# A fused vision-tower kernel on Trainium2: the first product of a step, its silu and the GpSimd product are issued one step ahead of the second product

### What is the reference?

```python
# x: (128, 12, 224, 224); D = 192, INTER = 128, 8 experts, top 2 of them
pooled = x.reshape(Bb, Cc, n, K, n, K).sum(axis=(3, 5))          # 16 x 16 patches
h = einsum('bcij,ce->bije', pooled, channel_weights).reshape(Bb, 196, 192)
h = h + attn(layernorm(h))        # 64 query tokens over 132 key tokens, projection
x2 = layernorm(h).reshape(-1, D)
weights, indices = _gate(x2, gate_weight, gate_bias)             # per token: 2 of 8 experts
cw = zeros((T, E)).at[arange(T)[:, None], indices].add(weights)
h1 = einsum('td,eid->tei', x2, w1)
h3 = einsum('td,eid->tei', x2, w3)
y = einsum('tei,edi,te->td', silu(h1) * h3, w2, cw)              # all 8 experts, weighted
z = silu(x2 @ sw1.T) * (x2 @ sw3.T) @ sw2.T                      # the shared expert
out = h + y + z
```

### What does the change do?

On TensorE, a step now begins with the first product of the next step, behind a wait for the silu of the step before; then come the wait for the h product of two steps earlier, the second product of this step, the second layer of two steps earlier, and the items. On ScalarE the silu of the next step stands ahead of the items of this one, and waits for the reader of its silu buffer instead of for the h product. On GpSimd the product of the next step stands ahead of the items of this one. One of each is issued ahead of the first group, and none ahead past the last. VectorE's and the DMA queue's lists are not touched.

```diff
@@ GpSimd
-            def ffn_pool(g, left):
+            def ffn_pool(g, left, last=False):
                 for step in range(STEPS):
-                    scale(g, step)
+                    if step + 1 < STEPS:
+                        scale(g, step + 1)
+                    elif not last:
+                        scale(g.plus(1), 0)
                     step_pool(g, step, left)
@@ ScalarE
+            def silu_act(g, step):
+
+                c, e = divmod(step, EX)
+                n = CHUNKS[c][2]
+                act.wait_ge(h1_ready, g.at(STEPS, step + 1))
+                back, before = (g, step - 2) if step >= 2 else (g.minus(1), step - 2 + STEPS)
+                if back.k is not None or back.off >= 0:
+                    if before % EX == NE:
+                        act.wait_ge(h_done, back.at(STEPS, before + 1))
+                    else:
+                        act.wait_ge(scaled, back.at(CW_USES, before // EX * NE + before % EX + 1))
+                nc.scalar.activation(silu[(g.par + step) % 2][:, 0:n], h_ps(g, step, 0)[:, 0:n], ACT.Silu)\
+                  .then_inc(silu_done, 1)
+
-            def ffn_act(g, left):
+            def ffn_act(g, left, last=False):
                 for step in range(STEPS):
                     c, e = divmod(step, EX)
-                    n = CHUNKS[c][2]
-                    act.wait_ge(h1_ready, g.at(STEPS, step + 1))
-                    wait(act, h_done, g.at(STEPS, step - 1))
-                    p = (g.par + step) % 2
-                    nc.scalar.activation(silu[p][:, 0:n], h_ps(g, step, 0)[:, 0:n], ACT.Silu).then_inc(silu_done, 1)
+                    if step + 1 < STEPS:
+                        silu_act(g, step + 1)
+                    elif not last:
+                        silu_act(g.plus(1), 0)
                     if e == 1 and 0 < c <= QCH:
                         evacuate(g, c - 1)
                     step_act(g, step, left)
@@ TensorE
+            def layer1(g, step, k):
+
+                c, e = divmod(step, EX)
+                query, col, n = CHUNKS[c]
+                o = h_ps(g, step, k)
+                w = (k * EX + e) * INTER
+                if query:
...
+                else:
+                    last = mm(o[:, 0:n], Wx[:, w:w + INTER], X2T[:, col:col + n], start=True, stop=True)
+                last.then_inc(h1_ready if k == 0 else h3_ready, 1)
+
-            def ffn_pe(g, left, first=False):
+            def ffn_pe(g, left, first=False, last=False):
                 for step in range(STEPS):
-                    c, e = divmod(step, EX)
-                    query, col, n = CHUNKS[c]
+                    if step + 1 < STEPS:
+                        wait(pe, silu_done, g.at(STEPS, step))
+                        layer1(g, step + 1, 0)
+                    elif not last:
+                        wait(pe, silu_done, g.at(STEPS, step))
+                        layer1(g.plus(1), 0, 0)
                     wait(pe, h_done, g.at(STEPS, step - 1))
-                    for k, o in ((0, h_ps(g, step, 0)), (1, h_ps(g, step, 1))):
-                        if k == 1 and step >= 2:
-                            layer2(g, step - 2)
-                        elif k == 1 and not first:
-                            layer2(g.minus(1), step - 2 + STEPS)
...
-                        last.then_inc(h1_ready if k == 0 else h3_ready, 1)
+                    layer1(g, step, 1)
+                    if step >= 2:
+                        layer2(g, step - 2)
+                    elif not first:
+                        layer2(g.minus(1), step - 2 + STEPS)
                     step_pe(g, step, left)
@@ each of the three, around the groups
+            layer1(G(None, 0), 0, 0)
             ffn_pe(G(None, 0), 2, True)
...
-            ffn_pe(G(None, 7), 0)
+            ffn_pe(G(None, 7), 0, last=True)
```

More of the change, by code:

```diff
@@ L764, in _ @@
                 step_pool(G(None, -1), step, 2)
+            scale(G(None, 0), 0)
             ffn_pool(G(None, 0), 2)
@@ L770, in _ @@
             ffn_pool(G(None, 6), 1)
-            ffn_pool(G(None, 7), 0)
+            ffn_pool(G(None, 7), 0, last=True)
         @block.scalar
@@ L912, in _ @@
                 step_act(G(None, -1), step, 2)
+            silu_act(G(None, 0), 0)
             ffn_act(G(None, 0), 2)
@@ L918, in _ @@
             ffn_act(G(None, 6), 1)
-            ffn_act(G(None, 7), 0)
+            ffn_act(G(None, 7), 0, last=True)
         @block.vector
@@ L1493, in layer2 @@
                 last.then_inc(l2_step, 1)
-            def ffn_pe(g, left, first=False):
-                for step in range(STEPS):
-                    c, e = divmod(step, EX)
-                    query, col, n = CHUNKS[c]
-                    wait(pe, h_done, g.at(STEPS, step - 1))
-                    for k, o in ((0, h_ps(g, step, 0)), (1, h_ps(g, step, 1))):
-                        if k == 1 and step >= 2:
-                            layer2(g, step - 2)
-                        elif k == 1 and not first:
-                            layer2(g.minus(1), step - 2 + STEPS)
[L1505 to L1511, removed]
-                        last.then_inc(h1_ready if k == 0 else h3_ready, 1)
+            def layer1(g, step, k):
[4 more added lines that the diff above has]
+                if query:
+                    w, at = slice(w, w + INTER), slice(col, col + n)
+                    last = products(o[:, 0:n], [WT0h[:, w], WT0l[:, w], WT0h[:, w], WT1s[:, w], WT1s[:, w]],
+                                    [x0h[:, at], x0h[:, at], x0l[:, at], x1h[:, at], x1l[:, at]])
+                else:
+                    last = mm(o[:, 0:n], Wx[:, w:w + INTER], X2T[:, col:col + n], start=True, stop=True)
+                last.then_inc(h1_ready if k == 0 else h3_ready, 1)
```

### Where does the old version spend its time?

One profiled execution on the slowest core, in us unless ns is written; L12 is line 12 of the kernel. 1 busy time (PEld: TensorE's weight loads), 2 busy tenths in 40 slices (PEclk: granted clock), 3 DMA queues, 4 the chain that ended last, 5 costly groups with the idle time before them and its releaser, 6 DMA issues.

```text
span 1931.4 us, 29969 instructions
## 1 busy us (share of the span) xinstructions
PE 1563.9 (81%) x9094; PEld 1222.1 (63%) x9094; DVE 1123.9 (58%) x2060; ACT 879.8 (46%) x2809; POOL 759.0 (39%) x761
## 2 busy tenths in 40 slices
PE   2612787998789887988779988898879988898897
PEld 1201664886558765777558765687658765787676
DVE  5847475566647665466646675476657675254521
ACT  2333644556435644536435654356535554234321
POOL 4336234523363234523354242633354233633332
PEclk9855798999889998999989998899999999999999
DMA  9887676667557786676657787667667684223230
GB/s 342 355 325 305 246 262 238 233 261 281 212 211 263 275 284 210 239 268 240 234 197 276 253 283 252 211 253 288 234 212 275 256 291 128 65 61 96 78 98 24
DMA packets 127672, 440.11 MB, mean 228 GB/s; under 512 B 14221, under 2 KB 80930, under 8 KB 105998
## 3 DMA queue, kind: packets, MB, share of 16 engines
q1 hardware_dynamic: 126390, 436.79, 63.4%
q10 hardware_dynamic: 1112, 1.30, 0.3%
HBM read 413.86 MB, written 20.07 MB: 225 GB/s over the span
## 4 chain that ended last, share of the span: by engine, by line
PE 31%; issue 31%; POOL 17%; DVE 9%; DMA 5%; ACT 4%; SPq 1%; POOLq 0%; ACTq 0%; DVEq 0%
PE bank L1491 12%; POOL ffn L752 11%; PE bank L1335 10%; DVE pooled L942 3%; POOL stat L707 3%; DMA xt<-in_x 2%; PE bank L1511 2%; DVE ffn L1248 1%; DMA ffn<-cw_rows 1%; PE bank L1403 1%; ACT xt L797 1%; ACT L905 1%; POOL SPT L686 1%; ACT ffn L905 1%; PE bank L1390 1%
## 5 line engine op out<-in xcount | busy, mean ns | idle before, releaser
L752 POOL TENSOR_TENSOR ffn<-ffn 128x384 f32<-128x384 f32 (+2 forms) x448 | 508.4, 1137 | 1000.7 <-ACT ffn L905 988.3
L1491 PE MATMUL bank<-W2T,ffn 128*128 128x192 f32 (+1 forms) x3600 | 744.6, 346 | 19.9 <-DVE stage L1229 11.4
L1248 DVE TENSOR_TENSOR ffn<-bank,ffn 128x384 f32<-128x384 f32 (+2 forms) x504 | 312.5, 621 | 665.8 <-POOL ffn L752 419.2
L1491 PEld LDWEIGHTS bank<-W2T,ffn 128*128 128x128 f32 (+1 forms) x3600 | 640.3, 201 | 81.3 <-issue 19.5
L905 ACT ACTIVATE ffn<-bank 128x384 f32<-128x384 f32 (+2 forms) x504 | 272.9, 543 | 442.6 <-PE bank L1511 251.9
L942 DVE TENSOR_REDUCE pooled<-xt 128x3 f32<-128x768 f32 (+2 forms) x375 | 448.1, 1196 | 20.5 <-DMA xt<-in_x 19.8
L797 ACT ACTIVATE xt<-xt 128x256 f32<-128x256 f32 x809 | 329.6, 414 | 86.8 <-DMA xt<-in_x 79.2
L1511 PE MATMUL bank<-X2T,Wx 126*128 126x384 bf16 (+2 forms) x720 | 249.2, 363 | 94.8 <-DVE ffn L1248 89.4
L1511 PEld LDWEIGHTS bank<-X2T,Wx 126*128 126x128 bf16 x720 | 69.7, 100 | 162.4 <-DVE ffn L1248 121.5
L1335 PE MATMUL bank<-x0h,WT0h 128*128 128x512 f32 x288 | 143.3, 498 | 23.0 <-DVE ffn L1248 23.0
L797 ACT ACTIVATION_READ_ACCUMULATOR xt<-xt 128x1 f32 x809 | 158.6, 196 | 0.0
(11 more groups left out here) (234 smaller groups left out, 1731.7 us busy)
## 6 DMA issues: line engine op xcount, KB each, us to landing
xt<-in_x SPq DMA_DIRECT2D x168, 1792.0 KB, 7.5
ffn<-cw_rows SPq DMA_DIRECT2D x192, 256.0 KB, 5.5
ffn<-cw_rows SPq DMA_DIRECT2D x192, 192.0 KB, 7.0
out<-stage SPq DMA_DIRECT2D x192, 96.0 KB
ffn<-cw_rows SPq DMA_DIRECT2D x64, 224.0 KB, 7.3
h2q<-Msb SPq DMA_DIRECT2D x64, 54.0 KB
ffn<-in_L_ffn_w SPq DMA_DIRECT2D x2, 768.0 KB
attw<-in_L_ffn_w SPq DMA_DIRECT2D x1, 512.0 KB
```

The source lines that it names most:

```text
L752: nc.gpsimd.tensor_tensor(out=cwb[slot][:, 0:n], in0=silu[(g.par + step) % 2][:, 0:n], in1=cwb[slot][:, 0:n], op=ALU.mult).then_inc(scaled, 1)
L1248: v.tensor_tensor(out=h[step % HR][:, 0:n], in0=h_ps(g, step, 1)[:, 0:n], in1=(silu[p] if e == NE else cwb[(c * NE + e) % CW_RING])[:, 0:n ...
L1491: last = mm(o, h[step % HR][:, 128 * t:128 * t + m], W2T[:, e, :], start=(e == 0 and t % 2 == 0), stop=(e == NE), skip_group_check=True)
```

### How fast was the old version?

| | before |
|---|---|
| median of 3 runs | 1929.23 us (1926.97 to 1930.57) |
| profiled execution, its own time | 1933.19 us |
| its span in the trace | 1931.4 us |
| mean granted TensorE clock | 0.919 |
| PE busy | 1563.9 us (81%) |
| PEld (weight loads) busy | 1222.1 us (63%) |
| DVE busy | 1123.9 us (58%) |
| ACT busy | 879.8 us (46%) |
| POOL busy | 759.0 us (39%) |

### What was predicted before the run?

The prediction took TensorE to bound the kernel, losing 117.8 us mostly to waits for the h product. It summed 23 + 32 = 55 us, plus 10 us each for other waits and clock, to 75 us less: 1,858 us, range 1,810 to 1,905.

### What happened to the run time?

Run time went down by 6.8%.

The changed kernel takes 1799.56 us (median of 4 runs, 1794.41 to 1801.92) against 1929.9 us before (4 runs, 1926.97 to 1930.74): 0.9324 of the time, 95% interval 0.9301 to 0.9346, or 130.3 us less. The profiled execution has a span of 1792.6 us against 1931.4 us, 138.8 us less.

The account below looks back on a forecast made before the run.

Parts of the forecast that it names:

- the clock's term: On TensorE in the loop: granted clock of 0.91 to 0.97 drops behind pauses; fewer pauses were to save 10 us.
- the key steps' term: TensorE's waits for the h product ahead of the key products, 95 us: about a third, 32 us, counted as gain.
- the price of the chain: First product, silu, GpSimd product, VectorE product for 512 columns: 0.38 + 0.60 + 1.27 + 0.69 = 2.94 us without hand-offs.
- Query steps: TensorE's waits for the h product ahead of the query products: 23 us, to go nearly whole.
- the gate steps: Steps where VectorE runs without pause: 0.94 us pooling, 0.69 or less product, about 1 us gate work; no lead changes that.
- TensorE's other waits: TensorE's waits for VectorE's and ScalarE's items: shrink where VectorE gets to its items earlier, 10 us less.
- The other side: Late weight rows on GpSimd and early silu on ScalarE cost 0.2 us in each of 504 steps: about 1,945 us; slower, chance 0.08.
- The second product's place: On TensorE: the second product, which VectorE's product waits for, now stands before the eight second-layer matmuls (1.46 us); no gain given.

### Why the prediction named the right way and too small a gain

**The outcome, and its main cause.** The kernel took 1799.56 us, not 1,858, and 10 us below the range of 1,810 to 1,905. The main cause is that the silu and GpSimd's product no longer stand in their queues behind those engines' items for other stages: with both put back and only TensorE ahead the kernel took 1916.96 us, so 117 of the 130 us hang on these two. With GpSimd's product alone behind its items it took 1860.14 us, with the silu alone behind its items 1874.1 us. Each order brings something without the other (about 57 us for the silu's, 43 us for GpSimd's), and together they bring some 18 us more. The steps of the prediction that failed are the size of the clock's term, the size of the key steps' term, and under it the price of the chain: it was taken from links that stood alone, while in the queues they stood behind other items.

**What bounds the kernel.** The prediction said TensorE, and its idle time ahead of its own products, 117.8 us, as the wait for the h product of two steps earlier. That was right in the main: 112.4 of the 117.8 us were that wait. The idle time fell to 52.7 us; the prediction took 55 us off, and 65.1 us went. The wait for the h product alone fell by 74.5 us, and 11.0 us of waiting for a silu, which the change brought, stand against that.

**Query steps: 23 us.** The prediction had them go whole. Nearly so: 23.0 us of idle time fell to 6.0 us. All seven of these waits stood behind GpSimd's powers (3.27 us in the fourth group), a cause that the prediction did not name.

**Key steps: about a third of 95 us.** This step failed. The wait fell by 48.1 us, from 94.8 to 46.7. The prediction discounted it for the gate steps, where VectorE is full, and that was sound: steps 30 to 37 of one group went only from 23.75 to 22.08 us. But much of the waiting was elsewhere, at GpSimd's powers. One key pause of 3.4 to 3.65 us stood there in each of seven groups, 24.8 of the 94.8 us, and none is left. The prediction priced the chain at 0.38 + 0.60 + 1.27 + 0.69 us, which holds only while the queues are empty; behind a power of 2.90 us or an exp with its two table loads it is several microseconds longer. Steps 42 to 45, where the powers are, went from 23.54 to 14.03 us.

**TensorE's other waits: 10 us.** Mis-sized: its idle time fell by 84.5 us in all, so 19.4 us beside the 65.1. It could have been more: in steps 14 to 17 TensorE now arrives before a transfer and stands for it. The waits for the transfer, ahead of the matmul that reads its rows, went from 1.5 us (3 times) to 12.0 us (7 times), and in one group these steps went from 10.18 to 11.91 us. A part of the gain turned into this new wait.

**The clock: 10 us.** This was the largest error of the sum. The same 9094 matmuls were busy for 1509.6 us instead of 1563.9, 54.3 us less, with the mean granted clock at 0.950 instead of 0.919. The prediction had the rows (eight matmuls of 2.34 us at half clock against 1.46 us) and the clock of each stretch, but took a round figure instead of working it out: 0.919 over 1931.4 us is 313 us at half clock. That the pauses set it and that it costs time of its own is shown by the kernel before with useless matmuls in four pauses of a group: the clock rose from 0.923 to 0.941, and it took 1906.64 us, 18.6 us less, with no wait removed. That run had 71 us less at half clock, the change 134 us less; at the same rate the clock would be worth 35 us of the kernel's time, an estimate, and still the term with the largest error. How the rest of the 54.3 us divides between clock and shorter waits no run here shows.

**The sum.** Predicted 55 + 10 + 10 = 75 us; in the two profiled executions 65.1 + 19.4 + 54.3 = 138.8 us, and 130.3 us by the medians. 75 us off 1929 us is 1,854 us; the prediction wrote 1,858. Its time for the other side does not follow either: 0.2 us in each of 504 steps is 101 us, and beyond all gain that would be 2,030 us and not 1,945.

**The other side.** The prediction feared that the weight rows, needed a step earlier, would come late. They did somewhat: GpSimd's product waited for them 70.2 us (12 times) instead of 12.2 us (once). But GpSimd has the lead of a step now, and VectorE's waits for it still fell from 419.2 to 137.9 us. Its second fear, that the silu ahead of ScalarE's items would hold up TensorE, did not come true on balance: the silu behind them cost 74.5 us.

**The second product's place** ahead of the second layer was named in the prediction and not priced. Put back alone it cost 27 us (1826.56 us); given alone to the kernel before it brought 8 to 11 us (1918.65 against 1929.73 us, 0.9960 by the ratio). It pays more once VectorE's first operand is early.

### What carries over to other kernels?

When every engine works a list in order, price a hand-off by what stands before it in the queue, not by its own length: look up the longest foreign instruction of each engine on the chain (here a power of 2.90 us and a table load of 1.28 us) and the steps where it stands. Issuing work a step ahead pays in full only if every engine of the chain takes it up ahead of its other items: of 130 us here, one that did not gave back 61 us or 75 us, and two that did not 117 us. And price removed TensorE pauses twice, once as idle time and once as the half clock behind them. The time at half clock follows from the mean granted clock and the span, and half of its busy part is what TensorE's busy time can lose; of the kernel's time less came back here, as filling pauses brought 18.6 us for 71 us of it.

### What did the hardware show that I had not expected?

- Filling pauses of TensorE with useless matmuls made the kernel faster: 1906.64 against 1925.25 us, with the stretch around one filled pause at 9.26 us and full clock instead of 10.62 us and 0.84.
- Behind a pause of 3.65 us eight second-layer matmuls took 2.96 us, and 1.61 us where TensorE had not paused. The length of a pause alone does not decide it: behind one of 2.94 us, in the kernel with GpSimd's product behind its items, the eight took 1.61 us at a granted clock of 1.00, while in the kernel before the stretch with a pause of 2.87 us had a granted clock of 0.84.
- A power of 98x16 elements on GpSimd takes 2.90 us, a product of 128x448 elements 1.13 us: the small instruction is the one that blocks the queue.
- A change of ScalarE's table cost 1.30 us from the end of one instruction to the start of the silu, 1.28 us of it the load (853.67 to 854.97 in the kernel with the silu behind ScalarE's items). "ScalarE: Activation LUTs" of the Trainium skill, section "What ACT_TABLE_LOAD costs", has about 1283 ns for the load, which this trace shows too, and 2.66 us for the whole switch with a drain, of which this trace shows nothing: here the measurement decides for 1.30 us.
